# Query filler at an even pace behind six early heads, and the last down-projection chunk by halves of the rows

**Profiler page.** The page is one execution under the profiler, slowest core; times in us unless marked ns, Lnnn a source line. Parts: engine busy times, 40 slices in busy tenths (PEclk is TensorE's granted clock), DMA queues, the critical chain, the costliest instruction groups (busy, mean ns, idle before and its releaser), DMA issues.

```text
span 5076.7 us, 61766 instructions; the slowest of 8 cores (5064.5 to 5076.7 us)
## 1 busy us (share of the span) xinstructions
PE 4901.4 (97%) x25871; PEld 2379.5 (47%) x26384; DVE 884.2 (17%) x1655; ACT 605.6 (12%) x900; POOL 252.5 (5%) x482
## 2 busy tenths in 40 slices
PE   7999998889999999999999999999999999999995
PEld 3566665544444444444444444444444444444442
DVE  0466666411130000000000000000000111001111
ACT  0356655400020000000000000000000000000001
POOL 1000000000000000000000000000000000000000
PEclk9999999999999999999999999999999999999998
DMA  9633332585654434334344443444447555545567
GB/s 150 113 73 66 78 68 61 130 203 120 134 111 89 83 68 82 76 74 91 75 94 82 86 92 77 94 81 88 90 78 190 110 110 109 94 90 112 109 154 237
DMA packets 127040, 523.13 MB, mean 103 GB/s; under 512 B 12848, under 2 KB 12848, under 8 KB 93744
## 3 DMA queue, kind: packets, MB, share of 16 engines
q0 software_dynamic: 68832, 356.55, 39.8%
q1 hardware_dynamic: 40016, 122.73, 7.2%
q10 hardware_dynamic: 17920, 39.85, 2.3%
HBM read 804.82 MB, written 70.78 MB: 172 GB/s over the span
## 4 chain that ended last, share of the span: by engine, by line
PE 89%; DMA 3%; DVE 2%; another core or an unknown queue 2%; issue 2%; SPq 2%; ACT 1%; POOL 0%; DVEq 0%; ACTq 0%; POOLq 0%
PE ps L700 23%; PE ps L677 23%; PE ps L673 23%; PE ps L527 7%; PE ps L598 6%; PE ps L577 2%; PE ps L541 1%; PE ps L506 1%; DMA xown<-XO 1%; DMA qwb<-QW 1%; SPq L371 1%; DVE sbs L762 1%; PE ps L516 1%; PE ps L552 0%
## 5 line engine op out<-in xcount | busy, mean ns | idle before, releaser
L677 PE MATMUL ps<-x2T,gub 128*128 128x512 bf16 x5397 | 1630.6, 379 | 6.3 <-issue 0.2
L673 PE MATMUL ps<-x2T,gub 128*128 128x512 bf16 x5389 | 1627.1, 379 | 5.6
L700 PE MATMUL ps<-wdb,hres 128*128 128x512 bf16 x5394 | 1182.3, 379 | 5.8
L673 PEld LDWEIGHTS ps<-x2T,gub 128*128 128x128 bf16 x5504 | 538.8, 98 | 649.0 <-issue 1.1
L677 PEld LDWEIGHTS ps<-x2T,gub 128*128 128x128 bf16 x5504 | 538.7, 98 | 649.0 <-issue 0.8
L700 PEld LDWEIGHTS ps<-wdb,hres 128*128 128x128 bf16 x5504 | 538.6, 98 | 649.4
L598 PE MATMUL ps<-owb,attnT 128*128 128x512 bf16 x2004 | 442.1, 380 | 16.5 <-DVE st L822 13.4
L527 PE MATMUL ps<-xown,qwb 128*128 128x512 bf16 x1718 | 410.2, 379 | 1.8 <-ACT QP L920 1.1
L993 ACT ACTIVATE sgb<-ps 128x1024 f32<-128x1024 f32 (+1 forms) x89 | 88.5, 994 | 2250.6 <-PE ps L677 2250.6
L871 DVE TENSOR_TENSOR hb<-sgb,ps 128x1024 bf16<-128x1024 f32 x56 | 68.4, 1221 | 1478.8 <-ACT sgb L993 1478.8
L598 PEld LDWEIGHTS ps<-owb,attnT 128*128 128x128 bf16 x2048 | 200.5, 98 | 256.2 <-issue 17.3
(11 more groups left out here) (93 smaller groups left out, 1531.0 us busy)
## 6 DMA issues: line engine op xcount, KB each, us to landing
gub<-GATE POOLq DMA_DIRECT2D x86, 1024.0 KB, 9.2
gub<-UPW POOLq DMA_DIRECT2D x86, 1024.0 KB, 13.8
wdb<-DWT POOLq DMA_DIRECT2D x168, 512.0 KB, 5.6
owb<-OW POOLq DMA_DIRECT2D x64, 512.0 KB, 7.8
qwb<-QW POOLq DMA_DIRECT2D x30, 1024.0 KB, 10.4
bp<-BPAIR SPq DMA_DIRECT2D x16, 1024.0 KB, 6.3
h_sp<-hb SPq DMA_DIRECT2D x56, 256.0 KB, 10.1
hres<-h_sp SPq DMA_DIRECT2D x7, 2048.0 KB, 43.1
```

The source lines that it names most:

```text
L673: e.matmul(bank(gb + sg - sa), gub[:, j % 3, 0, ic, :], x2T[:, sg, ic, :], start=ic == 0, stop=ic == IC - 1)
L677: mm = e.matmul(bank(ub + sg - sa), gub[:, j % 3, 1, ic, :], x2T[:, sg, ic, :], start=ic == 0, stop=ic == IC - 1)
L700: mm = e.matmul(bank(i), hview(j)[:, 128 * i:128 * i + 128], wdb[:, g % 4, j - 4 * k, :], start=j == 0, stop=j == NJ - 1)
```

**Old kernel.**

| what | value |
|---|---|
| three timed runs | 5069.84, 5738.66, 5775.26 us |
| profiled execution: its time | 5078.28 us |
| its span, slowest core | 5076.7 us (cores 5064.5 to 5076.7) |
| TensorE matmuls busy | 4901.4 us (97%) |
| VectorE, ScalarE, GpSimd busy | 884.2, 605.6, 252.5 us |
| mean granted TensorE clock | 0.990 to 0.992 on all cores |
| matmuls of attention's filler, down-projection | 410.2 us, 1182.3 us busy |
| last 47 us of the span (5030 to 5077) | TensorE 0 us busy, DMA engines 0.96 busy, 335 GB/s |

**Reference program.**

```python
def attn(x, Wq, Wkv, Wo):              # x: 4 x 2048 x 4096
    q = (x @ Wq).reshape(B, S, 32, 128)
    k, v = split(x @ Wkv)              # one key/value head of 128 for all
    s = einsum('bqhd,bkd->bhqk', q, k) * scale + slope[h] * (k_pos - q_pos)
    p = softmax(where(causal, s, -inf))
    return einsum('bhqk,bkd->bqhd', p, v).reshape(B, S, H) @ Wo

def ffn(x, w_gate_up, w_down):         # 2*11008 x 4096, 4096 x 11008
    gate, up = split(x @ w_gate_up.T)
    return (silu(gate) * up) @ w_down.T

x = layernorm(x + attn(x, ...))
x = layernorm(x + ffn(x, ...))
```

**Patch.** Attention: six heads instead of five are projected ahead, their weights and those of the other half's keys are issued in another order, and `fill_to` loses its bursts before a new head pair.

Down-projection: the last chunk runs all 22 blocks for half 0 and then all 22 for half 1. Its weights have to stay in SBUF for that: blocks 0 to 3 stay in the ring, and block k from 4 on goes into the place of half 0 of h that block k-4 has used up (`s_a7`). For this h is laid out by halves, in SBUF and in its DRAM spill. Reading y back goes to other places and waits for other blocks, the last chunk's result stays in `yx`, and the stores of the output are split into other pieces.

```diff
-    h_sp = nc.dram_tensor("h_sp", [NJ, 128, NTOK], BF16, kind="Internal").ap()
+    h_sp = nc.dram_tensor("h_sp", [7, 128, 2, 8, 512], BF16, kind="Internal").ap()
...
-    NPRE = 5
+    NPRE = 6
...
     def fill_to(u):
-        if u >= 246:
-            return NFIL
-        goal = int(round(NFIL / 246.0 * u))
-        if u % 16 >= 12:
-            goal = max(goal, min(NFIL - 2 * IC,
-                                 (2 * (u // 16 + 2) - NPRE) * 2 * IC))
-        return min(goal, NFIL)
+        last = 222
+        head = (NH - 2 - NPRE) * 2 * IC
+        if u <= last:
+            return head * u // last
+        return min(NFIL, head + (NFIL - head) * (u - last) // (246 - last))
...
-    hres0 = at("hres0", [128, 14, NTOK], BF16, 0)
+    hres0 = at("hres0", [128, 2, 14, 512], BF16, 0)
...
-    YJ = [7, 21, 31, 39, 47, 55, 69, 77]
+    YBLK = [None, 3, 3, 7, 9, 10, 14, 14]
...
+    W0 = (NHC - 1) * NBD
...
+    def wd_view(g, j):
+        k = g % NBD
+        if g < W0 or k < 4:
+            return wdb[:, g % 4, j - 4 * k, :]
+        return hview(j - 16)[:, 0]
...
-            for g in range(NHC * NBD):
+            for g in range(W0 + 4):
...
+            for k in range(4, NBD):
+                e.wait_ge(s_a7, k - 3)
+                for base, qa, qb in W7DST[k - 4]:
+                    e.dma_start(HRES[base][:, 0, qa - base:qb - base, :],
+                                DWT[NHC - 1][:, qa + 16:qb + 16, :]).then_inc(
+                                    s_w7[k % 4], 16)
...
             for i in range(8):
-                e.wait_ge(s_db, (NHC - 1) * NBD + YJ[i] // 4 + 1)
-                e.dma_start(ybuf[i][:, 0:3584], y_sp[i][:, 0:3584]).then_inc(
-                    s_yl[i], 16)
-            for i in range(8):
+                if i == 0:
+                    e.wait_ge(s_a7, NBD - 1)
+                else:
+                    e.wait_ge(s_db, W0 + YBLK[i] + 1)
+                e.dma_start(ybuf[i][:], y_sp[i][:, 0:3584]).then_inc(s_yl[i], 16)
+            for i in range(4, 8):
                 e.wait_ge(s_f1, i + 1)
                 e.dma_start(OUT[i][:, 0:2048], ybuf[i][:, 0:2048]).then_inc(
                     s_out, 16)
...
             q_pre(2)
             q_pre(3)
+            q_pre(4)
             kv_other(0)
-            q_pre(4)
+            q_pre(5)
             kv_other(1)
...
-            for hc in range(NHC):
+            for hc in range(NHC - 1):
                 d_block(NBD * hc, 0)
                 for k in range(1, NBD):
                     d_block(NBD * hc + k, 0)
                     d_block(NBD * hc + k - 1, 1)
                 d_block(NBD * hc + NBD - 1, 1)
+            for half in range(2):
+                for k in range(NBD):
+                    d_block(W0 + k, half)
```

More of the change, by code:

```diff
@@ L105, in build_program @@
     s_hr, s_wd, s_yr = sems("hr", 7), sems("wd", 4), sems("yr", 8)
-    s_ys, s_yl = sems("ys", 8), sems("yl", 8)
+    s_ys, s_yl, s_w7 = sems("ys", 8), sems("yl", 8), sems("w7", 4)
+    s_a7 = nc.alloc_semaphore("s_a7")
     s_db, s_ya = nc.alloc_semaphore("s_db"), nc.alloc_semaphore("s_ya")
@@ L202, in build_program @@
     sgb = at("sgb", [128, 2, NTOK], F32, 184320)
-    hb = at("hb", [128, 2, NTOK], BF16, 192512)
+    hb = at("hb", [128, 2, 2, 512], BF16, 192512)
     wdb = at("wdb", [128, 4, 4, 512], BF16, 94208)
@@ L206, in build_program @@
     yxb = at("yxb", [128, 2, 512], F32, 110592)
-    hres0 = at("hres0", [128, 14, NTOK], BF16, 0)
[L208 to L212, removed]
-    YJ = [7, 21, 31, 39, 47, 55, 69, 77]
-    ybuf = [at("ybuf%d" % i, [128, H], F32, YOFF[i]) for i in range(8)]
+    hres0 = at("hres0", [128, 2, 14, 512], BF16, 0)
+    hres1 = at("hres1", [128, 2, 10, 512], BF16, 114688)
+    hres2 = at("hres2", [128, 2, 6, 512], BF16, 196608)
+    hres3 = at("hres3", [128, 2, 32, 512], BF16, 28672)
+    hres4 = at("hres4", [128, 2, 24, 512], BF16, 135168)
+    YOFF = [143360, 14336, 94208, 0, 120832, 61440, 75776, 28672]
+    YBLK = [None, 3, 3, 7, 9, 10, 14, 14]
+    ybuf = [at("ybuf%d" % i, [128, 3584], F32, YOFF[i]) for i in range(8)]
     st6 = at("st6", [128, 8, NHC, 6], F32, 208896)
@@ L222, in yx, with hbase, htile @@
         return yxa[:, i] if i < 6 else yxb[:, i - 6]
+    HRES = {0: hres0, 14: hres1, 24: hres2, 30: hres3, 62: hres4}
+    def hbase(j):
+        return [b for b in HRES if b <= j][-1]
     def hview(j):
[L225 to L233, removed]
+        return HRES[hbase(j)][:, :, j - hbase(j), :]
+    def htile(j, i):
+        t = 128 * (i % 4)
+        return HRES[hbase(j)][:, i // 4, j - hbase(j), t:t + 128]
+    W0 = (NHC - 1) * NBD
+    W7DST = []
+    for k in range(4, NBD):
+        pieces, j0 = [], 4 * k
+        for q in range(4 * (k - 4), 4 * (k - 4) + min(4, NJ - 4 * k)):
+            base = hbase(q)
+            if pieces and pieces[-1][0] == base:
+                pieces[-1][2] += 1
+            else:
+                pieces.append([base, q, q + 1])
+        W7DST.append(pieces)
+    W7CNT = [sum(len(W7DST[i - 4]) for i in range(4 + k % 4, k + 1, 4))
+             for k in range(NBD)]
+    def wd_view(g, j):
[3 more added lines that the diff above has]
+        return hview(j - 16)[:, 0]
     def xa_chunk(i, hc):
@@ L314, in _ @@
             e.dma_start(qwb[:, 0], QW[3]).then_inc(s_qw[0], 16)
-            for g in range(4):
-                c = slice(8 * g, 8 * g + 8)
-                e.dma_start(xz0[:, c, :], XZ[0][:, c, :]).then_inc(s_xz[g], 16)
             e.wait_ge(s_qmm, 4)
@@ L321, in _ @@
                 c = slice(8 * g, 8 * g + 8)
+                e.dma_start(xz0[:, c, :], XZ[0][:, c, :]).then_inc(s_xz[g], 16)
+            e.wait_ge(s_qmm, 6)
+            e.dma_start(qwb[:, 2], QW[5]).then_inc(s_qw[2], 16)
+            for g in range(4):
+                c = slice(8 * g, 8 * g + 8)
                 e.dma_start(xz1[:, c, :], XZ[1][:, c, :]).then_inc(s_xz[4 + g], 16)
-            for i in range(5, NH):
+            for i in range(6, NH):
                 e.wait_ge(s_qmm, 2 * (i - 3) + 2)
@@ L402, in _ @@
                 e.wait_ge(s_hd, j + 4)
-                e.dma_start(h_sp[j], hb[:, j % 2]).then_inc(s_hs[j % 2], 16)
+                e.dma_start(h_sp[(j - NRES) // 8][:, :, (j - NRES) % 8, :],
+                            hb[:, j % 2]).then_inc(s_hs[j % 2], 16)
             e.wait_ge(s_ff, NJOB)
@@ L408, in _ @@
             for i in range(7):
[L409 to L412, removed]
+                dst = (hres3[:, :, 8 * i:8 * i + 8, :] if i < 4
+                       else hres4[:, :, 8 * i - 32:8 * i - 24, :])
+                e.dma_start(dst.rearrange("p s j t -> p s (j t)"),
+                            h_sp[i].rearrange("p s j t -> p s (j t)")).then_inc(
+                                s_hr[i], 16)
             for hc in range(NHC):
@@ L427, in _ @@
                     s_out, 16)
-            e.wait_ge(s_out, 16 * 16)
+            e.wait_ge(s_out, 16 * 24)
         @blk.tensor
@@ L684, in d_block @@
                 if half == 0:
-                    e.wait_ge(s_wd[g % 4], 16 * (g // 4 + 1))
+                    if g >= W0 + 4:
+                        e.wait_ge(s_w7[k % 4], 16 * W7CNT[k])
+                    else:
+                        e.wait_ge(s_wd[g % 4], 16 * (g // 4 + 1))
                     if k == 0:
@@ L699, in d_block @@
                     for i in range(4 * half, 4 * half + 4):
-                        mm = e.matmul(bank(i), hview(j)[:, 128 * i:128 * i + 128],
-                                      wdb[:, g % 4, j - 4 * k, :],
+                        mm = e.matmul(bank(i), htile(j, i),
+                                      wd_view(g, j),
                                       start=j == 0, stop=j == NJ - 1)
@@ L706, in d_block @@
                     mm.then_inc(s_ya, 1)
-            for hc in range(NHC):
+                elif hc == NHC - 1:
+                    mm.then_inc(s_a7, 1)
+            for hc in range(NHC - 1):
                 d_block(NBD * hc, 0)
@@ L870, in _ @@
                         e.wait_ge(s_hs[j % 2], 16 * ((j - NRES) // 2))
-                e.tensor_tensor(dst[:, 512 * sa:512 * sb], sgb[:, k % 2, 0:w],
-                                bank(ub, sb - sa), ALU.mult).then_inc(s_hd, 1)
+                e.tensor_tensor(
+                    dst[:, sa:sb],
+                    sgb[:, k % 2, 0:w].rearrange("p (s t) -> p s t", t=512),
+                    bank(ub, sb - sa).rearrange("p (s t) -> p s t", t=512),
+                    ALU.mult).then_inc(s_hd, 1)
             for hc in range(NHC):
@@ L884, in _ @@
                     for i in range(4 * half, 4 * half + 4):
-                        dst = ybuf[i][:, 3584:H] if hc == NHC - 1 else yx(i)
-                        e.tensor_tensor(dst, bank(i), yx(i), ALU.add).then_inc(
+                        e.tensor_tensor(yx(i), bank(i), yx(i), ALU.add).then_inc(
                             s_y, 1)
@@ L889, in _ @@
                     for i in range(4 * half, 4 * half + 4):
-                        dst = ybuf[i][:, 3584:H] if hc == NHC - 1 else yx(i)
```

(21 more changed lines are left out.)

**Predicted.** TensorE was taken to bound the kernel nearly everywhere. Terms 18 (end) + 9 (pace) + 6 (sixth head) - 4 (stalls) = 29 us off 5070 to 5078 gave 5044 us, range 5026 to 5064.

**Effect.** The edit hardly moved the run time (-0.46%).

The changed kernel takes 0.9954 of the time of before, with an interval of 0.9932 to 0.9976: about 23 us faster (0.0046 of 5071 us). In four of the eight executions of either kernel one die or both are granted a lower clock; the ratio leaves these out, what stays lies at 5043.37 to 5071.72 us for the changed kernel and at 5069.84 to 5072.16 us for the one before, and over all eight the medians are 5104.73 and 5245.17 us.

The account below looks back on a forecast made before the run.

Parts of the forecast that it names:

- the pace: Attention: even filler should recover some 9 us of TensorE's waits of 14.3 us (score eviction) and 13.1 us (transposed probabilities).
- the sixth head: Ahead of attention: gives the other keys' transfer time to land, saving TensorE's 6.3 us wait; the filler it removes is moved.
- the tail: After the last matmul: half the output is stored earlier under TensorE, leaving 36 us instead of 54.5, a gain of 18.
- the price of the last chunk's weights: First half pass of the last chunk: a weight block lasts 3.5 us instead of 7; 4 us of stalls charged.
- the drain: End of attention, without filler: the rest of the two waits, beyond the some 9 us recovered, belongs here.
- the 2 us for the landing: End of kernel: landing of the stores, added to 9 us before the first store and 25 us for 8.4 MB.
- The 77 us: Last chunk: row tiles 0 to 3 end about 77 us earlier, from 22 half blocks of 16 matmuls at 0.22 us.
- The forecast's way to a slower kernel: Last chunk: 18 weight blocks landing one in 5.6 us rather than 3.5, 38 us of stalls, about 5082 us.

**Why the prediction came near in its sum, and which of its steps failed.**

The forecast was 29 us of gain, 5044 us; measured were about 23 us (ratio 0.9954, interval 0.9932 to 0.9976), which on 5071 us is 5048 us, inside the forecast's 5026 to 5064. Of the eight executions themselves three lie inside it. That the sum came so near is in part luck, since its two halves were off in opposite directions. It gave attention 15 us (9 for the pace, 6 for the sixth head) and the last chunk 14 (18 off the tail, less 4 of stalls). The attention part put alone into the kernel before measured about 20 us (0.9961, interval 0.9942 to 0.9981); the last chunk adds some 4 to it (0.9954), which the timings don't resolve. **The step that failed is the price of the last chunk's weights**, 4 us of stalls forecast and 8 to 11 measured (0 to 5 before); beside it the gain of the even pace was sized too small.

**The main cause is the filler pace in attention.** With the even pace put alone into the kernel before, the time fell to 0.9971 (0.9947 to 0.9995), about 15 us of the 23. Filler is the matmuls of later heads' projections, which keep TensorE busy between the dependent units of attention. The old rule fell behind, and from 746 us on put all 32 matmuls of a half head into one unit ahead of a new head pair (7.07 us in one piece at 802 us); then it left 11 us of units with none, in which TensorE waited for VectorE. With about 7 filler matmuls in each unit its idle time from 200 to 895 us fell from 27.1 to 12.0 us. The forecast had the mechanism and gave it 9 us: of 27.4 us of waits for the score eviction and the transposed probabilities it took the rest for the drain, the last units, which have no filler left. But 16.9 of them lay ahead of 895 us and so of the drain, and 5.3 of these were left with the even pace.

**The sixth head.** It was forecast to save the 6.3 us that TensorE waited for the other half's keys, and otherwise only to move filler. Pace and sixth head together gave 0.9961 (0.9942 to 0.9981). By timing alone that doesn't differ from the pace alone; in the traces the wait, 3.7 to 6.3 us on eight cores before, is gone on all eight cores with six heads, and attention ends at 952.7 instead of 958.6 us (median of eight cores, six heads with the even pace against five). The traces bear the term out; the timings don't resolve it.

**The end.** The forecast was a tail, from the last matmul to the end, of 36 instead of 54.5 us, since stores at 336 GB/s set it and half of them move ahead of the last matmul. It measured 32.7 us on core 0 of the changed kernel and 33.6 in the median with the last chunk changed alone (from the start of the last matmul): first store 8 us behind the last matmul (9 forecast), 8.4 MB in 24.6 us (25 forecast), and the 2 us for the landing were counted twice. The gain is 19 to 21 us, not 18. (The 77 us by which the first half was to end earlier counts 22 full half blocks; the last one has two weight tiles, so it is 344 matmuls, 76 us, which changes nothing in the sum.) The Trainium skill, page "DMA: Bandwidth & Descriptors", section "Specifications", gives about 358 GB/s as a core's limit to HBM. The trace of before agrees, with 345 to 354 GB/s on core 0 from 5036 to 5066 us; in the changed kernel's tail it holds for the mean alone, 342 GB/s, made of 411 from 5034 to 5050 us and 297 from 5050 to 5056. Why the rate falls there wasn't followed up.

**The price.** The forecast charged 4 us of stalls for the faster stream of weights in the first half pass, the pass of the last chunk over its first 512 rows. With the last chunk changed alone TensorE waited 8.0 to 10.7 us for these weights on the eight cores, where it had waited 0 to 5.1 before, and the down-projection took 8.6 us more than before. The step that was wrong is the average over the whole half pass: a block needs 3.1 us of all transfer engines and has 3.5, so little is left for the y and residual traffic, which the forecast put on top without a size or a place. That traffic is not spread. In the first 35 us of the chunk its queues take a third of the engines (24.3% and 8.2% beside 68.5% for the weights, 101%), so 3.86 MB of weights come in 35 us, one 0.52 MB block in 4.75 us instead of 3.5; nearly all the waits lie there, and behind them, with 84.0% for the weights, there are next to none. With the late weight loads left out of the changed kernel, so that their part of the result is not computed, the ratio was 0.9933 (0.9909 to 0.9956) and TensorE waited 2.3 us instead of 8.6 on core 0. The forecast's way to a slower kernel, blocks landing one in 5.6 us through all 18, came neither in its rate nor in its length: some 7 blocks landed one in 4.75 us, and the rest in time.

So the last chunk nets less than the 14 us forecast, and how much less stays open between 4 and 12. Its own timing, 0.9991 (0.9956 to 1.0026), is too wide to say; on top of the attention part the timing shows 4 us, no more resolved; the mean span over all cores fell by 7 us with the last chunk alone and by 4 on top of the attention part; and the stages read in one trace net 12 us against the trace of before (21.0 less 8.6) and 8 against that of the even pace alone (18.9 less 10.6). The trace of before is of an execution 9 us longer than the timed median, and so the pieces read against it add to more than the timed 23 us: with the pace alone the down-projection starts 23.9 us earlier in the traces, for 15 us by timing.

**What to carry to other kernels.**

Filler work that keeps an engine busy between dependent units is worth most when it is even: a burst ahead of a deadline takes the filler from the units behind it, and a pace slightly higher from the start (with five heads ahead 7.2 matmuls in a unit instead of 7.0) needs no burst. Before doubling the rate of a weight stream, add up the transfers of the first stretch of the new stage and not of the whole of it: averages that fit can still stall where other traffic is bunched. When stores set the tail, finishing half of the rows early halves their part of it (50 to 24.6 us), and the price of finishing early is to be taken off.

**What the runs showed of the hardware.**

The loads that cast float32 to bfloat16 moved 161 to 168 GB/s per full engine share, counted at the destination (3.86 MB in 68.5% of 35 us; 12.58 MB in 31.5% of 237 us before). In the same 35 us the residual's plain loads moved 232 (1.97 MB in 24.3%) and y's plain stores 376 (1.08 MB in 8.2%): a written byte of the cast took 1.4 to 2.3 times the engine time of a plain one. While three queues shared full engines, a 512 KB weight load took 14 to 15 us to land; in the 45 us behind, with the y traffic gone, 5.8.

Between the end of attention and the down-projection the profiles differ by a wait that the change doesn't name: once, about a third into the output projection (at 1111 us on core 0 before), TensorE waited 9.2 to 13.4 us for VectorE on all cores before, and 0 to 8.8 us with the pace alone. It doesn't follow the pace: it was 9.1 to 12.4 us in the changed kernel and 3.0 to 12.2 with the last chunk changed alone, whose attention is that of before. It was read from one execution of each, and its cause is not known.
